# A second graph convolution in another order: raw relu output times a column-centred W2, then rstd, then M

## The diff under test

Normalising is linear, so it is moved behind the product with W2. The mean over the hidden features is taken out of the weights: from each column of gamma x W2 its mean over the 512 hidden features is subtracted (w2c). The raw relu output is transposed (hT, four transposes in place of the four products with M), split, and multiplied by w2c (hW). VectorE then multiplies by rstd and adds beta x W2 (z3), and one fp32 matmul applies M (y3). The statistics are needed first at z3. The row t, the row sums of M and the shift for h are gone; b2 enters as half of b2 that is added to x3, and the sum is doubled in res4. The bias product bW has eight matmuls in place of four. The orders of all four engines and of the loads are new; scores wait for masked0 as well.

```diff
--- before.py
+++ after.py
@@ -46,51 +46,56 @@
 ORDER = {
     "P": (
-        "qk@0 v@0 gram scores@0 bias2 scores@1 Dn0 qk@2 probsT0@0 probsT1@0 bW v@2 ctx@0 Dinv0 scores@2 o@0 wa probsT0@1 probsT1@1 M0",
-        "ctx@1 x1T@0 scores@3 sT@0 o@1 probsT0@2 z@0 probsT1@2 qk@4 v@4 y1@0 Dn1 ctx@2 x1T@1 scores@4 x2T@0 sT@1 o@2 probsT0@3",
-        "probsT1@3 u@0 z@1 scores@5 ctx@3 Dinv1 v2@0 y1@1 qk@6 x1T@2 probsT1@4 s2@0 o@3 probsT0@4 y2@0 sT@2 M1 ctx@4 x2T@1 v@6 z@2",
-        "u@1 scores@6 v2@1 mx@0 probsT1@5 s2@1 y1@2 h@0 probsT0@5 x1T@3 o@4 y2@1 sT@3 scores@7 x2T@2 ctx@5 z@3 u@2 probsT0@6 y1@3",
-        "mx@1 v2@2 mh@0 s2@2 x1T@4 probsT1@6 o@5 y2@2 sT@4 h@1 x2T@3 ctx@6 z@4 u@3 probsT1@7 y1@4 mx@2 v2@3 x1T@5 o@6 s2@3 sT@5",
-        "probsT0@7 y3@0 y2@3 mh@1 ctx@7 x1T@6 x2T@4 h@2 z@5 sT@6 u@4 y1@5 o@7 v2@4 mx@3 z@6 s2@4 y3@1 x2T@5 y2@4 y1@6 x1T@7 u@5 h@3",
-        "sT@7 mh@2 v2@5 mx@4 x2T@6 z@7 s2@5 y3@2 y2@5 y1@7 u@6 h@4 v2@6 x2T@7 mh@3 s2@6 u@7 mx@5 y2@6 v2@7 y3@3 s2@7 mh@4 mx@6 y2@7",
-        "h@5 h@6 y3@4 mx@7 mh@5 h@7 y3@5 mh@6 mh@7 y3@6 y3@7",
+        "qk@0 v@0 scores@0 Dn0 scores@1 gram qk@2 probsT0@0 probsT1@0 bW v@2 ctx@0 Dinv0 scores@2 o@0 probsT0@1 probsT1@1 bias2",
+        "scores@3 ctx@1 wa M0 x1T@0 o@1 probsT0@2 sT@0 qk@4 z@0 Dn1 y1@0 probsT1@2 v@4 Dinv1 x1T@1 ctx@2 scores@4 x2T@0 sT@1 o@2 u@0",
+        "probsT1@3 probsT0@3 v2@0 scores@5 ctx@3 z@1 s2@0 qk@6 y1@1 probsT0@4 M1 x1T@2 y2@0 o@3 sT@2 v@6 x2T@1 probsT1@4 mx@0 z@2 u@1",
+        "scores@6 v2@1 ctx@4 y1@2 s2@1 h@0 y2@1 probsT0@5 x1T@3 probsT1@5 o@4 sT@3 scores@7 x2T@2 ctx@5 mx@1 u@2 z@3 hT@0 v2@2 y1@3",
+        "o@5 h@1 probsT1@6 x1T@4 s2@2 hT@1 sT@4 probsT0@6 probsT1@7 y2@2 ctx@6 z@4 x2T@3 hW@0 u@3 y1@4 probsT0@7 v2@3 o@6 x1T@5 s2@3",
+        "mx@2 sT@5 ctx@7 y2@3 y3@0 z@5 x2T@4 h@2 y1@5 u@4 x1T@6 o@7 hT@2 sT@6 v2@4 hW@1 x2T@5 z@6 mx@3 s2@4 y3@1 u@5 y1@6 x1T@7 y2@4",
+        "v2@5 hW@2 s2@5 sT@7 h@3 z@7 y3@2 y2@5 x2T@6 y1@7 mx@4 hT@3 u@6 h@4 v2@6 x2T@7 hW@3 s2@6 u@7 hT@4 y2@6 v2@7 mx@5 y3@3 s2@7",
+        "hW@4 y2@7 mx@6 h@5 y3@4 hT@5 mx@7 h@6 hW@5 h@7 hT@6 y3@5 hT@7 hW@6 hW@7 y3@6 y3@7",
     ),
...
     "V": (
-        "wqk qbias bv_low mask0@0 mask1@0 HT0 mask1@1 rsum1@0 rsum0@0 mask0@1 rsum1@1 wa Dinv0 sumadj ctx_low@0 rsum0@1 mask0@2",
-        "res1@0 stats1@0 mask1@2 x1@0 M0 rsum0@2 ctx_low@1 s8@0 mask0@3 rsum1@2 x1T_low@0 mask1@3 leaky@0 res1@1 rsum0@3 stats1@1",
-        "a1T@0 HT1 x1@1 rsum1@3 s8@1 res2@0 stats2@0 ctx_low@2 x2@0 mask0@4 mask1@4 x1T_low@1 b_low res1@2 stats1@2 leaky@1 Dinv1",
...
+        "wqk bv_low qbias HT0 mask1@0 mask0@0 mask1@1 rsum1@0 mask0@1 rsum0@0 Dinv0 rsum1@1 rsum0@1 sumadj ctx_low@0 mask0@2 res1@0",
+        "stats1@0 mask1@2 wa rsum0@2 x1@0 mask1@3 ctx_low@1 mask0@3 s8@0 HT1 rsum1@2 leaky@0 x1T_low@0 M0 rsum1@3 res1@1 a1T@0",
+        "bias2_low rsum0@3 stats1@1 Dinv1 res2@0 stats2@0 x1@1 b_low s8@1 x2@0 ctx_low@2 mask0@4 res1@2 x1T_low@1 mask1@4 leaky@1",
...
+LOADS = (
+    "x0T0 wq wk bias1 bias0 wv cols adjT x0T1 adj0 wqk2 w1l x0_0 wo x0T2 w2 rows x0T3 w1 adj x0_2 wv2",
+)
...
-        SCALAR_NORMS = ("4", "h")
+        SCALAR_NORMS = ("4",)
...
-            load("x0T0", x0T[:, 0:2], xT[:, 0:2])
-            load("wq", wqk_raw[:, 0], wqk[:, 0])
-            load("wk", wqk_raw[:, 1], wqk[:, 1])
-            load("cols", vec_s[:, 0:N_COLS], vec[:, 0:N_COLS])
-            load("wv", wvo_raw[:, 0], wvo[:, 0])
-            load("adj0", adj_s[:, 0:2], adj[:, 0:2])
-            load("x0T1", x0T[:, 2:4], xT[:, 2:4])
-            load("wo", wvo_raw[:, 1], wvo[:, 1])
-            load("wqk2", wqk2_raw[:, :], wqk2)
-            load("w1l", w1l_raw[:, :], w_l1)
-            load("rows", vec_s[:, N_COLS:], vec[:, N_COLS:])
-            load("x0_0", x0[:, 0:2], x[:, 0:2])
-            load("adjT", adjT_s[:, :], adjT)
-            load("wv2", wv2_raw[:, :, 2:], wv2)
-            load("x0T2", x0T[:, 4:6], xT[:, 4:6])
-            load("adj", adj_s[:, 2:8], adj[:, 2:8])
-            load("x0T3", x0T[:, 6:8], xT[:, 6:8])
-            load("w2", w2_raw[:, :], w2)
-            load("w1", w1_raw[:, :], w1)
-            load("x0_2", x0[:, 2:8], x[:, 2:8])
...
             def w2_low(_):
                 pool.wait_ge(signal("w2_high"), 1)
-                low(w2g[:, :], w2_s[:, 0], w2_s[:, 1]).then_inc(signal("w2_low"), 1)
+                low(w2c[:, :], w2_s[:, 0], w2_s[:, 1]).then_inc(signal("w2_low"), 1)
...
-            def t_row(g):
-
-                r = g % 2
-                pool.wait_ge(signal("bW"), 1)
-                pool.wait_ge(signal("m_sum"), g // 4 + 1)
-                if g > 1:
-                    pool.wait_ge(signal("x3b"), g - 1)
-                nc.gpsimd.tensor_tensor(t[:, r], bWT[:, :], m_sum[:, g:g + 1].to_broadcast([128, DIM]), ALU.mult).then_inc(signal("gpsimd_step"), 1)
-                pool.wait_ge(signal("gpsimd_step"), next_step("gpsimd_step"))
-                nc.gpsimd.tensor_tensor(t[:, r], t[:, r], row("b2"), ALU.add).then_inc(signal("t"), 1)
+            def half_b2_row(_):
+
+                pool.wait_ge(signal("loaded_rows"), 16)
+                nc.gpsimd.tensor_scalar(half_b2[:, :], row("b2"), 0.5, None, ALU.mult).then_inc(signal("half_b2"), 1)
 
             def x3b_sum(g):
 
                 r = g % 2
                 pool.wait_ge(signal("normed3"), g + 1)
+                pool.wait_ge(signal("half_b2"), 1)
                 if g > 1:
                     pool.wait_ge(signal("res4"), g - 1)
-                nc.gpsimd.tensor_tensor(x3b[:, r], x3[:, r], x3[:, r], ALU.add).then_inc(signal("gpsimd_step"), 1)
-                pool.wait_ge(signal("gpsimd_step"), next_step("gpsimd_step"))
-                pool.wait_ge(signal("t"), g + 1)
-                nc.gpsimd.tensor_tensor(x3b[:, r], x3b[:, r], t[:, r], ALU.add).then_inc(signal("x3b"), 1)
+                nc.gpsimd.tensor_tensor(x3b[:, r], x3[:, r], half_b2[:, :], ALU.add).then_inc(signal("x3b"), 1)
...
-            def mh(g):
-
-                pe.wait_ge(signal("normedh"), g + 1)
+            def h_transposed(g):
+
+                pe.wait_ge(signal("relu"), g + 1)
                 pe.wait_ge(signal("masked1"), GRAPHS)
                 if g > 1:
                     pe.wait_ge(signal("res4"), g - 1)
                 for c in range(KH):
-                    last = nc.tensor.matmul(ps[:, 2 + g % 2, 128 * c:128 * c + 128], hrel[:, g % 2, 128 * c:128 * c + 128], M[:, g, :], start=True, stop=True)
-                last.then_inc(signal("mh_written"), 1)
+                    last = nc.tensor.transpose(ps[:, 2 + g % 2, 128 * c:128 * c + 128], hrel[:, g % 2, 128 * c:128 * c + 128], ident[:, :])
+                last.then_inc(signal("hT_written"), 1)
+
+            def hW(g):
+
+                pe.wait_ge(signal("hT_low"), g + 1)
+                pe.wait_ge(signal("w2_low"), 1)
+                split_terms(ps[:, 2 + g % 2, 0:DIM], lambda l, c: hs[:, g % 2, l, c, :], lambda r, c: w2_s[:, r, c, :], KH).then_inc(signal("z3_written"), 1)
 
             def y3(g):
-                pe.wait_ge(signal("mh_low"), g + 1)
-                pe.wait_ge(signal("w2_low"), 1)
-                split_terms(ps[:, 2 + g % 2, 0:DIM], lambda l, c: mhs[:, g % 2, l, c, :], lambda r, c: w2_s[:, r, c, :], KH).then_inc(signal("y3"), 1)
+                pe.wait_ge(signal("z3"), g + 1)
+                nc.tensor.matmul(ps[:, 2 + g % 2, 0:DIM], M[:, g, :], z3[:, g % 2, :], start=True, stop=True).then_inc(signal("y3"), 1)
 
 
             def wa(_):
...
-                for c in range(KH):
-                    last = nc.tensor.matmul(b_l3(0)[:, 0:DIM], col("beta", KH)[:, c:c + 1].to_broadcast([128, 128]), w2_raw[:, c, :],
-                                            start=(c == 0), stop=(c == KH - 1))
+                for half, name in enumerate(("gamma", "beta")):
+                    for c in range(KH):
+                        last = nc.tensor.matmul(b_l3(0)[:, DIM * half:DIM * half + DIM], col(name, KH)[:, c:c + 1].to_broadcast([128, 128]),
+                                                w2_raw[:, c, :], start=(c == 0), stop=(c == KH - 1))
                 last.then_inc(signal("bW_written"), 1)
 
             def Dn(quad):
...
             def bW(_):
                 act.wait_ge(signal("bW_written"), 1)
-                nc.scalar.activation(bWT[:, :], b_l3(0)[:, 0:DIM], ACT.Copy).then_inc(signal("bW"), 1)
+                nc.scalar.activation(w2_mean[:, :], b_l3(0)[:, 0:DIM], ACT.Copy, scale=1.0 / HID)
+                nc.scalar.activation(bWT[:, :], b_l3(0)[:, DIM:2 * DIM], ACT.Copy).then_inc(signal("bW"), 1)
 
             def Dinv(quad):
                 act.wait_ge(signal("Dinv_written"), quad + 1)
...
                 act.wait_ge(signal("h_written"), g + 1)
                 if g > 1:
-                    act.wait_ge(signal("mh_written"), g - 1)
+                    act.wait_ge(signal("hT_written"), g - 1)
+                    act.wait_ge(signal("mean_varh"), g - 1)
                 nc.scalar.activation(hrel[:, g % 2], b_l3(g), ACT.Relu).then_inc(signal("relu"), 1)
```

(59 more changed lines are left out.)

33 lines of the change are left out of this document (23 added, 10 removed), and 52 rows, old and new, of the table ORDER.

## What the kernel has to compute

```python
def hypergraph_conv(x, adj, W, b):
    H = (adj != 0).astype(x.dtype)
    w = adj.reshape(N, -1)[:, :C]
    xw = jnp.einsum('ncd,hd->nch', x, W)
    Dn = jnp.einsum('nce,ne->nc', H, w)
    Dn = jnp.where(Dn > 0, 1.0 / Dn, 0.0)
    Be = H.sum(axis=1)
    Be = jnp.where(Be > 0, 1.0 / Be, 0.0)
    m = Be[:, :, None] * jnp.einsum('nce,nch->neh', H, xw)
    out = Dn[:, :, None] * jnp.einsum('nce,neh->nch', H, m)
    return out + b

h = jax.nn.relu(hypergraph_conv(x, adj, W1, b1))      # 128 x 512
h = (h - mean(h)) * rsqrt(var(h) + EPS_LN) * gamma + beta
y = hypergraph_conv(h, adj, W2, b2)                   # 128 x 256
x = _layernorm(x + (y + x))
```

## The kernel as it stood

| what | value |
|---|---|
| time, median of three runs | 167.95 us |
| span of the profiled execution, slowest core (its own time is this span) | 165.0 us |
| spans of the other cores | 160.0 to 164.9 us |
| busy: TensorE, its weight loads, VectorE, ScalarE, GpSimd | 138.3, 123.7, 118.9, 103.4, 100.6 us |
| TensorE busy from 30 to 60, 60 to 90, 90 to 120 us | 23.37, 26.23, 28.76 us |
| TensorE busy from 120 to 135, 135 to 150, 150 to 165 us | 15.00, 14.77, 8.43 us |
| granted TensorE clock in the same six stretches | 0.91, 0.92, 1.00, 1.00, 1.00, 0.96 |
| GpSimd: t (two steps a graph), x3b (two), shifth, each over eight graphs | 4.9 + 6.3, 5.2 + 5.9, 2.2 us |
| ScalarE: normalising of relu's output (L860), eight graphs | 6.5 us |
| VectorE: row sums of M (a_sum) | 1.4 us |
| TensorE: beta x W2 (L628) | 2.0 us |
| TensorE: end of v of the first pair | 13.14 us |

### Its profile

One profiled execution on the slowest core, in us unless ns is written; L12 is line 12 of the kernel. 1 busy time (PEld: TensorE's weight loads), 2 busy tenths in 40 slices (PEclk: granted clock), 3 DMA queues, 4 the chain that ended last, 5 costly groups with the idle time before them and its releaser, 6 DMA issues.

```text
span 165.0 us, 3862 instructions; the slowest of 8 cores (160.0 to 165.0 us)
## 1 busy us (share of the span) xinstructions
PE 138.3 (84%) x1138; PEld 123.7 (75%) x1138; DVE 118.9 (72%) x449; ACT 103.4 (63%) x318; POOL 100.6 (61%) x179
## 2 busy tenths in 40 slices
...
DMA packets 4183, 7.98 MB, mean 48 GB/s; under 512 B 578, under 2 KB 1986, under 8 KB 4164
## 3 DMA queue, kind: packets, MB, share of 16 engines
...
## 4 chain that ended last, share of the span: by engine, by line
PE 42%; DVE 20%; issue 12%; POOL 8%; DMA 7%; ACT 5%; SPq 2%; POOLq 0%; DVEq 0%; ACTq 0%
PE ps L410 20%; DMA wqk_raw<-wqk_dram 7%; DVE probs L1000 4%; PE ps L531 3%; PE ps L465 3%; POOL rstd L348 3%; DVE x L989 3%; SPq L242 2%; PE ps L603 2%; DVE s_junk L907 2%; PE ps L582 2%; PE ps L408 2%; DVE stats L978 2%; PE ps L553 1%; PE ps L548 1%
## 5 line engine op out<-in xcount | busy, mean ns | idle before, releaser
L335 POOL TENSOR_TENSOR probs<-probs,rsum 128x512 f32<-128x512 f32 x16 | 17.1, 1071 | 24.0 <-DVE rsum L1012 24.0
L775 ACT ACTIVATE probs<-probs,neg_max 128x128 f32<-128x128 f32 x64 | 24.8, 396 | 7.5 <-DVE neg_max L1005 7.4
L1000 DVE CUSTOM_DVE_ANT_0 probs<-ps,adj_s 128x128 f32<-128x128 f32 x64 | 14.8, 285 | 11.2 <-PE ps L454 10.9
L348 POOL TENSOR_TENSOR rstd<-vareps,minus_half 128x1 f32<-128x1 f32 x32 | 18.2, 570 | 2.5
L344 POOL TENSOR_TENSOR vareps<-mv,eps 128x1 f32<-128x1 f32 x32 | 6.8, 212 | 18.1 <-DVE mv L984 18.0
L410 PE MATMUL ps<-x0s,wqk_s 128*128 128x256 f32 x96 | 12.3, 284 | 3.5 <-DVE wqk_s L894 2.3
L410 PEld LDWEIGHTS ps<-x0s,wqk_s 128*128 128x128 f32 x96 | 11.6, 188 | 4.3 <-issue 4.3
L989 DVE TENSOR_SCALAR x<-x,mv,rstd 128x256 f32<-128x256 f32 x24 | 13.2, 548 | 1.6 <-POOL rstd L348 1.5
L410 PE MATMUL ps<-w_s,mxs 128*128 128x512 f32 x48 | 13.7, 425 | 0.0
L978 DVE BATCH_NORM_STATS2 stats<-x 128x6 f32<-128x256 f32 x32 | 13.4, 417 | 0.5
L410 PE MATMUL ps<-w_s,mhs 128*128 128x256 f32 x96 | 12.9, 285 | 0.1
...
## 6 DMA issues: line engine op xcount, KB each, us to landing
...
```

Of the source, the lines that this page charges most:

```text
L335: nc.gpsimd.tensor_tensor(probs[:, r, s], probs[:, r, s], rsum[:, r, s].to_broadcast([128, 4, N]), ALU.mult).then_inc(signal(f"probs{half} ...
L348: power = nc.gpsimd.tensor_tensor(rstd[n][:, r:r + 1], vareps[n][:, r:r + 1], minus_half[:, :], ALU.pow)
L775: last = nc.scalar.activation(probs[:, r, slot, :], probs[:, r, slot, :], ACT.Exp, bias=neg_max[:, r, slot:slot + 1], accum_out=row_sum[:, ...
L1000: last = nc.vector.tensor_tensor_reduce(probs[:, r, slot, :], ps[:, slot // 2, N * (slot % 2):N * (slot % 2) + N], adj_s[:, g], 1.0, LOWES ...
```

## Forecast, written ahead of the run

TensorE was taken to set the pace from 90 us, the pipeline's fill before that and the last graphs' chain at the end. 167.95 + 1.3 - 2.4 - 3.0 = 163.9, with better packing 163.5 us, range 160.5 to 166.7.

## Measured

Faster: a run takes 8.4% less time than it did.

| what | before | after |
|---|---|---|
| time, median of four runs each | 167.45 us (166.89 to 168.56) | 154.05 us (153.02 to 154.90) |
| ratio, with its 95% interval | | 0.9156 (0.9059 to 0.9253) |
| profiled execution: its time, span of the slowest core | 165.0 us span | 153.02 us, 151.2 us span |
| TensorE busy on that core, and the rest of the span | 138.3, 26.7 us | 135.4, 15.8 us |
| VectorE held up (see below), that core | 15.3 us | 6.6 us |

The change takes off 13.4 us (167.45 - 154.05). The forecast was 163.5 us, with a range down to 160.5. In some executions the cores of a die run slower, and the ratios leave these out, as does the time of the blind search further down, where four of six executions were such (177.26 us; the median of all six is 179.72).

What follows compares the result with a forecast made beforehand.

Steps and rivals of the forecast that it cites:

- better packing: Middle of the kernel, where TensorE idles 10 of 60 us: may give a little more, 163.5 instead of 163.9 us.
- none of these three was the limit: Full stretch: ScalarE loses 6.5 us, GpSimd some 18; VectorE gains eight 0.48 us steps, sheds 1.4 us; none limits.
- TensorE's sum, +1.3 us: Full stretch: four products with M (8.8 us) become transposes (5.2 us), and the new product with M costs 4.9 us.
- the bias product: Early, where TensorE has gaps: doubled, it adds about 2.0 us of TensorE work, outside the +1.3 us.
- The head, -3.0 us: Start: first scores go ahead of the Gram product, up to 4 us, of which later loads give back some.
- The tail, -2.4 us: Last graph: 3.1 us of statistics to normalising leave the chain, transposes 0.5 us shorter; 0.5 + 0.6 + 0.1 us return.
- The slower rival: Adjacency sum or w2 loads cancel the head's gain, 3.3 us of TensorE work come through: 171 us; chance of slower 0.07.

Runs made afterwards that it cites:

- the blind search: Kernel before with only new stage orders, searched over a model in which VectorE never waits for GpSimd: 177.26 us, 1.0545.

## Looking back

### Why the prediction was wrong

The forecast was 163.5 us with a range of 160.5 to 166.7; the kernel took 154.05 us, 0.9156 (0.9059 to 0.9253) of the time before. Direction right, gain three times the forecast of 4.4 us.

**The main cause.** TensorE stood idle in the middle because VectorE was late, and VectorE was late because some of its instructions had to wait until GpSimd's running instruction ended. The new orders together with GpSimd's lighter load took more than half of this away. The gain came ahead of the tail, and most of it in the middle: of 13.0 us (mean of the cores) 3.2 up to the first result of layer 0 (the start of VectorE's step that adds the layer's input), 5.2 from there to the first of layer 2, 3.6 to the last of layer 2, and 1.0 in the tail. The forecast had the head and a small tail, and for the middle it had a loss of 1.3 us with 0.4 us of better packing against it. Between 20 and 100 us TensorE stood idle for 12.4 us before and for 3.4 after, of which 9.9 and 2.6 were waits for VectorE. Ahead of the longest, of 3.5 us, stood neg_max, a VectorE step of 0.17 us: it took 2.15 us beside a GpSimd weight split of 2.36 us and ended 0.02 us behind it, then 1.43 us beside the next. Ahead of the three next longest, of 2.1, 1.8 and 1.4 us, VectorE's steps took 2.1, 1.0 and 0.3 us more than their shortest. On the slowest core VectorE was held up for 15.3 us before (the time of its instructions above the shortest of the same form) and for 6.6 after. Two things did that:

- The new orders and loads, up to about 65 us. Kernels that had them reached the first result of layer 2 at 64.9 to 66.9 us with the old mathematics, at 65.0 with work of GpSimd's old size added, at 63.0 in full, and at 71.5 before. New orders and new loads were not run apart.
- The lighter load, from there on. From the first to the last result of layer 2 the new orders took 66.7 us with it, 71.4 with 17 us of GpSimd's work put back (results unread), and 73.3 with the old mathematics; before it was 70.3.

In the kernels that were run neither gives the gain alone. The new orders of layers 0 to 2 and the loads with the old mathematics, the rest fitted, took 166.17 us (-1.0%): what they gain early they lose later. The new mathematics in the old orders, placed by hand, took 178.10 us (+5.9%), in part because its longer bias product stood ahead of the first attention result. Both took 154.05 us (-8.4%), and both with GpSimd's work put back 164.28 us. That is 10.2 of the 13.4 us, but some 3 of them come from where the added steps stood in the tail, where GpSimd delivered late, and 1.1 from the head, before any added step ran.

That the mechanism alone costs time was shown without touching an order: with GpSimd's weight splits cut into pieces of 128x128 the kernel before took 162.47 us, -3.4%, although GpSimd was busier, and neg_max took 0.25 and 0.38 us at the place of the longest wait. And of two sets of orders from the same search for the old mathematics, the one whose model knew of this wait took 166.46 us, the one whose model didn't 177.26; that is one pair, and they differ in more than these waits.

**The step that failed: "none of these three was the limit".** The forecast saw that GpSimd loses some 18 us (measured 16.7) and ScalarE 6.5 us, said that neither these two nor VectorE was the limit, and gave this work no term in its sum. What GpSimd delivered late cost VectorE little before: 1.5 us of waits for rstd on the slowest core. GpSimd held VectorE up while it ran, for most of the 15.3 us, and the profile books that as VectorE's work. The sign was in the trace before: the group of neg_max with a mean of 495 ns on 128x4 numbers, and the timeline with 2.15 us for one of them. With the load put back the kernel lost 4.7 us between the first and the last result of layer 2 and 0.8 us just ahead of it.

**The middle as 0.4 us of "better packing".** Measured: -8.8 us (5.2 + 3.6). The forecast knew that TensorE idles 10 of 60 us there, and did not ask what each gap was made of. The largest, 3.5 us from 81.6 us on, had 3.2 us of held-up VectorE time ahead of it.

**TensorE's sum, +1.3 us and the bias product.** The terms were right: transposes 4.9 us (forecast 5.2), the product with M 5.1 (4.9), the bias product +1.6 (+2.0). The busy time still fell, from 138.3 to 135.4 us. On the slowest core TensorE had run at half clock four times before ahead of its last microseconds, for 3.4 us each; before the last of them, from 81.9 to 85.3 us, it had been busy for 0.23 us. After there was at most one on a core. The forecast priced the added work and not the clock that the gaps cost. In means of the cores 11.9 us ran at half clock before and 2.6 after, so the clock cost at most half of the difference, 4.7 us (an estimate); no run separates it from the gaps.

**The head, -3.0 us.** The forecast let the first scores go ahead of the Gram product. In means of the cores the scores came 2.2 us earlier and the first result of layer 0 came 3.2 us earlier, as forecast, and it was 3.0 us earlier with the old mathematics in the new orders too. 0.4 us of this is that the first weights came earlier (VectorE's first step, which waits for them, at 5.9 instead of 6.3 us in the mean); from core to core this time varies more, from 4.9 to 7.7 us. And the move alone didn't give it: with only the scores ahead of the Gram product, and ScalarE's copies moved for it, the kernel took 173.30 us, +2.9%, as TensorE then waited 4.2 us for the Gram copy. The early start paid where the loads and the stages behind it were ordered for it.

**The tail, -2.4 us.** Measured between the last relu and the last res4 (the step that adds layer 3's input): 7.5 us before, 6.2 after, -1.3, about half. The statistics left the chain, as forecast. But the last transposes began only at 140.55 us, 1.0 after the relu, as they waited for a sum of an earlier graph (139.98 to 140.40).

**The slower rival (171 us: the added TensorE work comes through whole)** did not happen: TensorE's busy time fell, and its gaps gave back more than the work cost.

**What stays open.** How the 13.4 us divide between orders, loads and GpSimd's load can't be given, since the orders are made for one load and the loads were never changed alone. Nor does the held-up time make up the gain by itself: it fell by 8.7 us. Nor is 166.17 us the best that the old mathematics can do in new orders: the early part of that kernel (66.9 us) with the later parts of the kernel before (70.3 and 21.3) would make 158.5 us against 163.1 in means of the cores, but no order was found that joins them, and the one that was found had the collision of a weight split and a normalise at a new place (2.42 us for a normalise of 0.4). The orders of this study's own search for the new mathematics gave 163.88 us, 9.8 above the change's; which of their differences matter was not taken apart.
